# Eight-head layer: edge terms and attention weights read by VectorE from PSUM

**Profile.** How to read it: one execution, slowest core, us unless ns; L and a number is a source line. 1 busy time by engine, 2 the same in 40 slices (tenths; PEclk the granted TensorE clock), 3 DMA queues, 4 the chain that set the end, 5 groups by cost and what they waited for, 6 DMA issues and landing times.

```text
span 5872.2 us, 81750 instructions
## 1 busy us (share of the span) xinstructions
PE 3581.8 (61%) x20528; PEld 3247.2 (55%) x20528; DVE 3585.3 (61%) x8199; ACT 2313.5 (39%) x5490; POOL 3134.4 (53%) x3142
## 2 busy tenths in 40 slices
PE   5888834555235555931766726577765667656766
PEld 3788823444235544721666625466664666646666
DVE  3865525666784445144677756477774777657776
ACT  3011104333233332442555521455544555445555
POOL 0277756777737773002766400476634766257662
PEclk9555557788667777975777757677776777767777
DMA  3233337666313332005655420355534555255552
GB/s 104 73 95 87 89 16 210 193 197 198 90 33 92 93 92 65 0 6 120 143 127 129 98 44 1 104 139 131 127 81 115 140 128 131 64 132 138 128 129 70
DMA packets 716753, 609.76 MB, mean 104 GB/s; under 512 B 471000, under 2 KB 611659, under 8 KB 715568
## 3 DMA queue, kind: packets, MB, share of 16 engines
q0 software_dynamic: 140800, 357.94, 22.4%
q1 hardware_dynamic: 575649, 248.42, 18.1%
HBM read 563.62 MB, written 42.34 MB: 103 GB/s over the span
## 4 chain that ended last, share of the span: by engine, by line
PE 28%; POOL 24%; DVE 15%; issue 14%; ACT 14%; DMA 3%; SPq 1%; DVEq 1%; ACTq 0%; POOLq 0%; PEldq 0%
POOL sb_rows L522 15%; PE bank_low L1958 9%; POOL sorted_edges L487 7%; ACT sb_sel L1898 7%; PE bank_high L1942 6%; ACT sb_sel L1901 3%; DVE sb_sums L2050 3%; PE bank_low L1242 2%; PE bank_high L1958 2%; PE bank_high L1513 1%; POOL sb_rows L1851 1%; DVE sb_sums L875 1%; PE bank_low L1524 1%; PE bank_low L1027 1%; PE bank_high L1242 1%
## 5 line engine op out<-in xcount | busy, mean ns | idle before, releaser
L1851 POOL DMA_INDIRECT sb_rows<-row_table,sb_src_i x1120 | 1059.5, 946 | 1557.8 <-DMA dst_table<-sb_w 1102.0
L1851 POOL DMA_INDIRECT sb_h<-row_table,sb_src_i x640 | 605.5, 946 | 275.6 <-issue 182.6
L1958 PE MATMUL bank_low<-sb_sel,sb_rows 128*128 128x128 f32 x3360 | 610.9, 352 | 198.4 <-ACT sb_sel L1901 148.2
L2050 DVE TENSOR_TENSOR sb_sums<-sb_sums,bank_low 128x256 f32 x1320 | 554.4, 420 | 228.7 <-PE bank_low L1958 118.1
L1958 PEld LDWEIGHTS bank_low<-sb_sel,sb_rows 128*128 128x128 f32 x3360 | 564.5, 260 | 203.5 <-ACT sb_sel L1901 150.5
L522 POOL DMA_INDIRECT sb_rows<-v_table,sb_src_i x440 | 512.6, 1165 | 235.3 <-issue 131.0
L1942 PE MATMUL bank_high<-sb_sums 128*128 128x4 f32 x3520 | 465.1, 261 | 246.5 <-DMA sb_sums<-dst_table 217.8
L1942 PEld LDWEIGHTS bank_high<-sb_sums 128*128 128x128 f32 x3520 | 475.3, 214 | 249.6 <-issue 231.0
L522 POOL DMA_INDIRECT sb_rows<-k_table,sb_src_i x440 | 493.6, 1122 | 193.9 <-issue 134.0
L1898 ACT ACTIVATE sb_sel<-sb_w 128x128 f32<-128x128 f32 x1760 | 555.0, 385 | 0.0
L487 POOL DMA_INDIRECT sorted_edges<-sb_sums x440 | 447.3, 1017 | 126.4 <-issue 117.2
(11 more groups left out here) (391 smaller groups left out, 7668.7 us busy)
## 6 DMA issues: line engine op xcount, KB each, us to landing
sb_sums<-q_table SPq DMA_DIRECT2D x440, 128.0 KB
sb_sums<-loc_rows SPq DMA_DIRECT2D x440, 128.0 KB
sb_rows<-in_dst_row SPq DMA_DIRECT2D x55, 512.0 KB, 3.8
sb_sums<-dst_table SPq DMA_DIRECT2D x1760, 2.0 KB
sb_edge<-run_flags SPq DMA_DIRECT2D x288, 84.0 KB
sb_rows<-row_table,sb_src_i POOLq DMA_INDIRECT x1120
sb_rows<-in_efT SPq DMA_DIRECT2D x55, 260.0 KB
row_table<-sb_h SPq DMA_DIRECT2D x4, 2843.8 KB
```

Source lines behind the costliest of these rows:

```text
L1851: pool.indirect_dma_start(out=ring_rows(m, t, 1)[:, 0, :], out_offset=None, in_=m.row_table[:, :], in_offset=bass.IndirectOffsetOnAxis(ap= ...
L1958: last = pe.matmul(f.products[q % 4][:, (2 * i + half) * P:(2 * i + half + 1) * P], row[:, half * P:(half + 1) * P], m.sel[:, t % RING, :] ...
L2050: dve.tensor_tensor(w, w, bank, ALU.add).then_inc(f.on_added, 1)
```

**Old kernel.**

| What | Value |
|---|---|
| Median of 3 runs | 5880.7 us |
| The profiled execution, its time | 5873.99 us |
| Its span | 5872.2 us |
| Granted TensorE clock, mean share of full speed | 0.711 |
| POOL busy | 3134.4 us (53%) |
| DVE busy | 3585.3 us (61%) |
| PE busy | 3581.8 us (61%) |
| Share of the ending chain: POOL gathers of L522 | 15% |
| Gathers of `k_table` (L522), 440 | 493.6 us, mean 1122 ns |
| Gathers of `v_table` (L522), 440 | 512.6 us, mean 1165 ns |
| L701 add of the edge term, 55 | 126.2 us, mean 2294 ns |

**Task.**

```python
src, dst = (edge_index[0], edge_index[1])
ep = ef @ We + be
scores = jnp.einsum('ehd,ehd->eh', q[dst], k[src] + ep[:, None, :]) * scale
scores = scores * ew[:, None]
m = jax.ops.segment_max(scores, dst, num_segments=n)
m = jnp.where(jnp.isfinite(m), m, 0.0)
ex = jnp.exp(scores - m[dst])
s = jax.ops.segment_sum(ex, dst, num_segments=n)
attn = ex / s[dst]
out = jax.ops.segment_sum(attn[:, :, None] * v[src], dst, num_segments=n)
```

**Modification.** In the scores stage TensorE multiplies each group's edge terms (128x256) by the identity into a PSUM bank, and VectorE's add reads the terms there. The terms alternate between banks 0 and 7. In the values stage ScalarE copies each group's attention weights (128x64) into one of banks 4 to 7, and VectorE's product reads them there. ScalarE now waits for the end of the softmax (`back_in`) before it makes the first selection, and in the first group of each turn for VectorE's product of the group before.

```diff
--- before.py
+++ after.py
@@ -542,6 +542,9 @@
     s.numbers_in = m.sem("scores_numbers_in")
     s.base_out = m.sem("scores_base_out")
     s.edges_free = m.sem("scores_edges_free")
+    s.terms_made = m.sem("scores_terms_made")
+    s.terms_read = m.sem("scores_terms_read")
+    s.terms = [m.banks[0 if j % 2 else 7][:, 0:K * DH0] for j in range(J)]
     s.chosen = m.sem("scores_chosen")
     s.sel_turned = m.sem("scores_sel_turned")
     s.sel_copied = m.sem("scores_sel_copied")
@@ -670,6 +673,9 @@
                     last = pe.transpose(m.banks[1 + half][:, k * P:(k + 1) * P], m.sel[:, j * K + half * 4 + k, :],
                                         m.ident)
                 last.then_inc(s.sel_turned, 1)
+            pe.wait_ge(s.edges_in[j], 16 * it + 16)
+            pe.wait_ge(s.terms_read, g + 2 if j == 0 else g + 1)
+            pe.matmul(s.terms[j], m.ident, s.edges[:, j, :, 4:ROW], start=True, stop=True).then_inc(s.terms_made, 1)
             pe.wait_ge(s.win_in[j], 16 * K * (it + 1))
             for k in range(K):
                 if k % 4 == 0:
@@ -689,17 +695,21 @@
     dve.sem_inc(s.win_free, J)
     dve.sem_inc(s.edges_free, J)
     dve.sem_inc(s.q_read, 4)
+    dve.sem_inc(s.terms_read, 2)
     dve.sem_inc(m.rows_free.sem, J)
     dve.sem_inc(s.begun, 1)
-    with step.loop(IT, J * 3) as it:
+    with step.loop(IT, J * 2) as it:
         for j in range(J):
             g = it * J + j
             dve.wait_ge(s.edges_in[j], 16 * it + 16)
             landed(m, dve, "keys", it, j)
             rows = m.rows[:, j * K:(j + 1) * K, 0:D]
             heads = rows.rearrange("p k (h d) -> p k h d", h=H0)
-            step(dve.tensor_tensor(heads, heads, s.edges[:, j, :, 4:ROW].unsqueeze(2).to_broadcast([P, K, H0, DH0]),
-                                   ALU.add))
+            dve.wait_ge(s.terms_made, g + 1)
+            terms = s.terms[j].rearrange("p (k d) -> p k d", k=K)
+            dve.tensor_tensor(heads, heads, terms.unsqueeze(2).to_broadcast([P, K, H0, DH0]), ALU.add
+                              ).then_inc(s.terms_read, 1)
+            dve.wait_ge(s.terms_read, g + 3)
             step.mark(dve.tensor_scalar(s.weight, s.edges[:, j, :, 2], float(DH0) ** -0.5, None, ALU.mult))
             for b in range(4):
                 dve.wait_ge(s.q_done, 4 * g + b + 1)
@@ -931,6 +941,9 @@
     a.added = Signal(m.sem("aggregate_added"))
     a.products = Signal(m.sem("aggregate_products"))
     a.added.total = 8
+    a.weighted.total = J
+    a.copied = m.sem("aggregate_copied")
+    a.attention = [m.banks[4 + j % 4][:, 0:K * H0].rearrange("p (k h) -> p k h", h=H0) for j in range(J)]
     for stage in AGGREGATES:
         a.chosen.plan(stage, G)
         a.weighted.plan(stage, G)
@@ -960,16 +973,15 @@
 
     a = m.ag
     bw, bp, ba = a.weighted.base[stage], a.products.base[stage], a.added.base[stage]
-    m.st.back_in.receive(dve, H0)
-    edges = m.edge[:, 0:T * H0].rearrange("p (t h) -> p t h", h=H0)
-    if stage == AGGREGATES[0]:
-        dve.sem_inc(a.added.sem, 8)
+    dve.sem_inc(a.added.sem, 8)
+    dve.sem_inc(a.weighted.sem, J)
 
     def weigh(it, j):
         g = it * J + j
+        dve.wait_ge(a.copied, g + 1)
         landed(m, dve, stage, it, j)
         rows = m.rows[:, j * K:(j + 1) * K, 0:D].rearrange("p k (h d) -> p k h d", h=H0)
-        dve.tensor_tensor(rows, rows, edges[:, bass.ds(g * K, K), :].unsqueeze(3)
+        dve.tensor_tensor(rows, rows, a.attention[j].unsqueeze(3)
                           .to_broadcast([P, K, H0, DH0]), ALU.mult).then_inc(a.weighted.sem, 1)
 
     def add(it, j):
@@ -999,7 +1011,9 @@
 
     a = m.ag
     a.begun.receive(act)
-    free = m.rows_free.base[stage] - J
+    m.st.back_in.receive(act, H0)
+    free, bw = m.rows_free.base[stage] - J, a.weighted.base[stage]
+    edges = m.edge[:, 0:T * H0].rearrange("p (t h) -> p t h", h=H0)
     with step.loop(IT, J) as it:
         for j in range(J):
             g = it * J + j
@@ -1009,6 +1023,8 @@
                                       bias=a.loc[:, bass.ds(g * K + k, 1)])
             step(last)
             act.activation(a.sel[j], a.sel[j], ACT.Relu, scale=-1.0, bias=1.0).then_inc(a.chosen.sem, 1)
+            act.wait_ge(a.weighted.sem, bw + g if j == 0 else bw + g - 3)
+            act.activation(a.attention[j], edges[:, bass.ds(g * K, K), :], ACT.Copy).then_inc(a.copied, 1)
 
 
 def aggregate_tensor(m, pe, stage):
```

**Outcome.** Change in run time: -2.6%.

The kernel after took 5728.4 us (median of 4 runs, 5725.6 to 5740.3), the kernel before on the same chip 5879.8 us (4 runs). The ratio is 0.9744 with a 95% interval of 0.9725 to 0.9764: 2.6% faster, some 150 us. The forecast was 5738 us (5718 to 5775), faster.

What follows compares the result with a forecast made beforehand. GpSimd's gathers were taken to bound both stages: 73 + 66 + 8 = 147 us saved, less some 3.5 us for a later start and perhaps a few for transfers, net about 142 us, giving 5738 us (8 in 10 between 5718 and 5775).

Steps and rivals of the forecast that it cites:

- GpSimd sets the pace: Both stages: GpSimd's gathers are the limit; in the scores stage busy 469.9 us, idle 127.6 us, all between issues.
- The 104.3 us behind TensorE: Values stage: GpSimd's idle time waiting on TensorE, 104.3 us, put at the stage's start.
- A gather makes no headway beside two SBUF operands; PSUM frees it: Both stages: one gather in eight is long, 2.56 or 2.28 us; beside a PSUM operand 0.94 us.
- The rival that the prediction named: Both stages: long gathers come from row traffic or order and stay; 5891 us, a slower end given 0.02.
- The sum, 73 us in the scores stage and 74 us in the values stage: Both stages: gathers shortened to 0.95 us save 73 us, then 66 plus 8 us; 147 us off the chain.
- The first term: Scores stage: 418 gathers shortened from 1.124 to 0.95 us save 73 us.
- Nothing else becomes the limit: Both stages: GpSimd takes 10.0 us per group, VectorE under 8, TensorE about 6 to 7, so GpSimd stays the limit.
- denser transfers: Both stages: transfers coming closer together may eat a few us more of the gain.
- 3.5 us given back by ScalarE's later first selection: Values stage's start: the first selection must await the softmax's end, so the first product starts some 3.5 us later.
- The waits in every fifth group: Values stage: ScalarE's wait in every fifth group has most of a 10 us period to hide in.
- The net forecast of 142 us: Whole kernel: 147 us off the chain, less the later start and denser transfers, leaves about 142 us.

**Why the prediction was right.**

**The main cause.** GpSimd's row gathers set the pace of both stages, and about one gather in eight (55 behind the 55 adds of the scores stage, 53 behind the 55 products of the values stage, of 440 gathers each) was held while VectorE read two SBUF operands. With one of the operands in PSUM it no longer is. The run that kept every copy and every wait of the change, and only let VectorE read from SBUF again, took 5877.6 us against 5873.8 us before (ratio 1.0001, 0.9991 to 1.0010) and its gathers 493.0 and 511.7 us; the kernel after took 5728.4 us and its gathers 416.0 and 436.9 us. The change's gain, 2.6%, is therefore in the place of the operand.

**"GpSimd sets the pace": right.** Before, gathers followed each other with only the 0.30 us between two issues, so every microsecond taken off a gather came off the stage: in the scores stage the gathers' busy time fell by 77.6 us and the stage by 77.8 us. The chain of waits of the kernel before, read from 1200 to 1224 us, was 86% gathers. The 104.3 us behind TensorE in the values stage were put at the stage's start; one wait of 101.5 us behind the softmax holds nearly all of it.

**"A gather makes no headway beside two SBUF operands; PSUM frees it": right for the gather that starts under the operation, and not for one already under way.** In every trace a gather that starts 0.07 us or more into VectorE's `tensor_tensor` of two SBUF operands ends 0.81 to 0.83 us after it, whether this takes 1.22, 1.23, 2.29 or 4.43 us. Alone it takes 0.95 us, so it loses the time from 0.13 us after its own start to the operation's end. With half of the edge terms read from SBUF, an operation of 1.22 us lengthened a gather by 0.67 us where it started 0.42 us into the operation; with a plain maximum of two SBUF operands added, one of 1.23 us did so by 0.25 us where the gather started 0.85 us into it. This is a hold to the operation's end and not a shared rate, and an operation on plain operands does it as well as one on a broadcast.

The gather under way when the operation starts is not held. In the scores stage of the kernel before, 48 of the 55 adds started during a gather, between 0.05 and 0.91 us after its start, and each of these gathers took its usual 0.94 to 0.95 us. This is the one in front of the 2.56 us gather; the add starts at 1198.40 us, 0.70 us into it:

```profile
1197.70 0.95 POOL L522 DMA_INDIRECT sb_rows<-k_table,sb_src_i  x1 [0.30 <-issue]
```

So of the gathers that meet one operation only one is long. The rare gathers that start just behind the operation show the order at its closest: in the kernel before two started 0.01 and 0.04 us into an add and took 0.94 and 0.95 us, and there the add took 2.34 and 2.36 us in place of 2.29. Whichever comes first goes on, and the other waits; what a gather needs in its first moments was not tested.

The rival that the prediction named, that the long gathers come from the rows' own traffic or from their order and would stay with a PSUM operand, falls with the main cause's two kernels: they gather the same rows in the same order, and in both stages the long gathers are there only where VectorE reads both operands from SBUF.

The Trainium skill, on the page "SBUF — State Buffer", section "Who interferes with whom", says that a VectorE instruction with two SBUF inputs contends with a GpSimd instruction that reads SBUF, and one with at most one SBUF input, outside the 2-port modes, doesn't. The traces agree: 2.56 us beside two SBUF operands, 0.95 us beside one. That it is the reading of the row numbers (`src_i`, in SBUF) that stands still fits that sentence, but no run separates it from the rest of the gather.

**The sum, 73 us in the scores stage and 74 us in the values stage: the second right, the first 5 us small.** The traces show 77.8 and 73.7 us. The first term counted only the 418 gathers of a window; the stage has 440, and their busy time fell by 77.6 us. With the scores stage alone changed the kernel took 5794.4 us, 79 us less than before.

**"Nothing else becomes the limit": right.** A group took 10.03 us in the scores stage and 10.01 us in the values stage against a forecast of 10.0. By the medians VectorE waited 2.2 and 3.2 us for the rows of a group, down from 3.8 and 4.6 us; TensorE's extra product took 0.60 to 0.70 us in 51 of the 55 groups (up to 1.22 us in the others) and VectorE's own operation 2.29 us as before. The few us put down for denser transfers left no mark either: a free gather took 0.95 us as before.

**"3.5 us given back by ScalarE's later first selection": right in size, not quite in mechanism.** 2.9 us were given back. Before the change ScalarE also began the first selection only at the end of the softmax (0.7 us after its last copy had started). What is new is that VectorE's product waits behind the selection and the copy where it ran beside them: TensorE's first product came 3.0 us later. The waits in every fifth group left no mark: the steady period is GpSimd's.

The net forecast of 142 us compares with 145.7 us between the two profiled spans and about 150 us by the ratio of the runs. Outside the two stages the profiled kernel after is 5.8 us longer (1.1 + 2.4 + 2.3); the later start of the values stage explains some 2.9 us of it, and the rest was not traced.

**What to carry to other kernels.**

Where GpSimd's indirect gathers are the chain, look in the timeline for the long one among equals and for what VectorE does beside it; if VectorE reads two SBUF operands there, put the smaller one in PSUM by an engine with time to spare. VectorE becomes no faster by it, so its own busy time says nothing about the gain. The cost per operation is its overlap with the gather that starts under it, hence it depends on the phase between the engines: size it from the held gathers themselves and not from the length of the operation.

**What the runs showed of the hardware that was not expected.**

The remainder of a held gather was the same 0.82 us also in the softmax, where VectorE still reads two large SBUF operands. In the kernel after:

```profile
1471.38 4.43 DVE L919 TENSOR_TENSOR sb_sums<-sb_sums,sb_w 110x4096 f32<-110x4096 f32 x1
1472.47 4.16 POOL L522 DMA_INDIRECT sb_rows<-v_table,sb_src_i  x1 [0.30 <-issue]
```

1475.81 us and 1476.63 us are 0.82 us apart. Behind VectorE's two-operand scans of 110x512 elements the remainder was 0.75 to 0.76 us in place of 0.82, in the kernel before as in the one after. Seventeen long gathers in and just ahead of the softmax, of 1.01 to 4.25 us, are why the mean over `v_table` is still 993 ns. They cost nothing, since the ring is full soon after and GpSimd waits 105.69 us for the values stage. The reduction of 128x2048 elements, with one SBUF operand, held no gather: those starting under it took 0.94 to 0.96 us, though it takes 2.29 us like the add.

One SBUF operand is not always harmless, however. VectorE's cast from bf16 to f32, SBUF to SBUF, held the one gather that started under it in the kernel after:

```profile
1460.15 0.39 DVE L968 CAST sb_w<-sb_loc 128x440 f32<-128x440 bf16 x1 [0.21 <-DVE sb_edge L722]
1460.31 1.05 POOL L522 DMA_INDIRECT sb_rows<-v_table,sb_src_i  x1 [0.30 <-DVE sb_edge L722]
```

The gather ends at 1461.36 us, 0.82 us after the cast. With the scores stage alone changed it was the same: 1.10 us, ending 0.81 us after. A copy of 128x128 f32, 0.23 us, had a gather start under it in the kernel before and in three of the experiments' kernels; these took 0.98 to 1.00 us and ended 0.81 to 0.82 us after the copy. So two SBUF operands are what holds a gather among the operations of these two stages, not the only thing that can. No run was made for it.

How much a given VectorE operation costs follows from the phase and could not be carried from one kernel to the next: 0.37 us per group were expected for both half-size operations, and the timelines show 0.67 and 0.25 us. Why the phases settle where they do was not tested.
